# Order of ScalarE's and VectorE's work on the keys in the first unit of a cross attention

## The edit

In the first unit of each cross attention, ScalarE copies out the transposed keys of tile k-1 between the square and the value copy of tile k, where it did so after the value copy of tile k-1; the last tile keeps its place. VectorE makes the low part of tile k-1 after the sum of tile k and ahead of its multiplication. The copy of tile k-1 therefore stands behind the square of tile k in ScalarE's order, where it stood ahead of it. The split of the weights, which comes at the end of each tile's work, no longer has the key copy of its own tile ahead of it. In every unit that attends, the reciprocal of the row sum stands ahead of the copy of the attention output, where it stood behind it. TensorE's and GpSimd's programs are as they were.

```diff
@@ ScalarE, step
                         nc.scalar.activation(sq[:], kbank[k % 2], ACT.Square, scale=HD ** -0.5).then_inc(k_squared, 1)
                         if attends:
                             exponential(n - UNIT_H, k, sbank)
+                        elif k > 0:
+                            place_k(n - 1, hf, k - 1, u)
                         act.wait_ge(v_proj, n + 1)
                         need(act, o_done, UNIT_H * (u - 1))
                         nc.scalar.activation(v[:, hf, k, :], vbank[:], ACT.Copy).then_inc(v_ready, 1)
-                        place_k(n, hf, k, u)
+                        if attends or k == CT - 1:
+                            place_k(n, hf, k, u)
@@ VectorE, step
                             maximum(a, k, sbank)
+                        elif k > 0:
+                            lo_of_k(n - 1, hf, k - 1)
                         dve.wait_ge(k_rstd, n + 1)
...
+                        if attends:
+                            inverse_sum(a, k)
                         if lag:
                             ot_place(a - 1, lb, lhf, lk, obank)
-                        if attends:
-                            inverse_sum(a, k)
-                        lo_of_k(n, hf, k)
+                        if attends or k == CT - 1:
+                            lo_of_k(n, hf, k)
```

## What the kernel has to compute

```python
q = rms_norm((latents @ Wq) per head, q_norm_w)        # 32 heads of 128
k = rms_norm((context @ Wk) per head, k_norm_w)        # 8 key heads of 128
v = context @ Wv
scores = einsum('bhgqd,bhkd->bhgqk', q, k) / sqrt(128) (+ mask)
probs = softmax(scores)
out = einsum('bhgqk,bhkd->bhgqd', probs, v) @ Wo
x = x + out
```

## Baseline

| | |
|---|---|
| time, median of 3 runs | 1559.72 us (1558.2 to 1561.12) |
| profiled execution | 1559.6 us, span 1557.8 us |
| TensorE (PE) busy | 1502.0 us, 96% of the span |
| VectorE (DVE) busy | 879.3 us, 56% |
| ScalarE (ACT) busy | 728.0 us, 47% |
| mean granted TensorE clock | 0.981 |
| first unit of layer 0 | from 92.8 us, its last transposes at 119.3 us |
| first unit of layer 1 | from 839.8 us, its last transposes at 869.0 us |

### One profiled run, no edit

One profiled execution on the slowest core, in us unless ns is written; L12 is line 12 of the kernel. 1 busy time (PEld: TensorE's weight loads), 2 busy tenths in 40 slices (PEclk: granted clock), 3 DMA queues, 4 the chain that ended last, 5 costly groups with the idle time before them and its releaser, 6 DMA issues. The chain is left out here.

```text
span 1557.8 us, 23628 instructions
## 1 busy us (share of the span) xinstructions
PE 1502.0 (96%) x8240; PEld 1272.6 (82%) x8240; DVE 879.3 (56%) x1702; ACT 728.0 (47%) x1359; POOL 312.6 (20%) x498
## 2 busy tenths in 40 slices
PE   8999999999999999979898999999999999998898
PEld 6878888888888888868577788888888888886787
DVE  6734554555545555748575455455555545685665
ACT  4634444544544445636264444444443444562443
POOL 2312221222222221033233221222222211100000
PEclk9999999999999999989999999999999999999899
DMA  8110000000100003356071000000000001242242
GB/s 315 51 65 27 16 28 19 19 25 15 34 18 19 25 13 114 109 184 237 26 272 31 14 15 28 7 20 20 7 27 7 20 20 46 91 154 75 77 167 95
DMA packets 29162, 99.36 MB, mean 64 GB/s; under 512 B 7024, under 2 KB 7536, under 8 KB 23504
## 3 DMA queue, kind: packets, MB, share of 16 engines
q1 hardware_dynamic: 29104, 98.60, 17.7%
HBM read 95.83 MB, written 2.75 MB: 63 GB/s over the span
## 5 line engine op out<-in xcount | busy, mean ns | idle before, releaser
L54 PE MATMUL c0a_kbanks<-c_wkv_lo_r,c_cT_hi 128*128 128x512 f32 x320 | 132.0, 412 | 4.1 <-PEq L455 3.0
L54 PE MATMUL c1a_kbanks<-c_wkv_lo_r,c_cT_hi 128*128 128x512 f32 x320 | 133.2, 416 | 2.4 <-PEq L455 1.2
L56 PE MATMUL c1a_kbanks<-c_wkv_hi,c_cT_lo_r 128*128 128x512 f32 x320 | 126.8, 396 | 0.0
L55 PE MATMUL c1a_kbanks<-c_wkv_hi,c_cT_hi 128*128 128x512 f32 x320 | 126.6, 396 | 0.0
L56 PE MATMUL c0a_kbanks<-c_wkv_hi,c_cT_lo_r 128*128 128x512 f32 x320 | 126.1, 394 | 0.0
L55 PE MATMUL c0a_kbanks<-c_wkv_hi,c_cT_hi 128*128 128x512 f32 x320 | 125.4, 392 | 0.0
L1597 DVE TENSOR_TENSOR g_stage_r<-c0a_ktbank,c0a_kT_hi 128x512 fp32r<-128x512 f32 x64 | 44.3, 692 | 125.1 <-ACT c0a_kT_hi L1515 125.1
L1526 ACT ACTIVATE c1a_p<-c1a_sm,c1a_nmax 128x512 f32<-128x512 f32 x64 | 46.4, 725 | 132.8 <-DVE c1a_nmax L1615 132.8
L1597 DVE TENSOR_TENSOR g_stage_r<-c1a_ktbank,c1a_kT_hi 128x512 fp32r<-128x512 f32 x64 | 44.3, 692 | 113.2 <-ACT c1a_kT_hi L1515 113.2
L1526 ACT ACTIVATE c0a_p<-c0a_sbank,c0a_nmax 128x544 f32<-128x544 f32 x64 | 45.8, 716 | 125.6 <-DVE c0a_nmax L1608 125.6
L1547 ACT ACTIVATE c1a_sq<-c1a_kbanks 128x512 f32<-128x512 f32 x64 | 38.2, 597 | 140.5 <-PE c1a_kbanks L56 140.5
(11 more groups left out here) (484 smaller groups left out, 4212.4 us busy)
## 6 DMA issues: line engine op xcount, KB each, us to landing
c_cT_lo<-in_ctx SPq DMA_DIRECT2D x64, 256.0 KB, 2.5
c_wkv_lo<-in_l_wo SPq DMA_DIRECT2D x16, 1024.0 KB, 4.8
g_stage<-in_l_wq SPq DMA_DIRECT2D x15, 1024.0 KB, 5.4
e_stage<-in_e_w SPq DMA_DIRECT2D x20, 768.0 KB, 4.1
c_wkv_lo<-in_l_wkv SPq DMA_DIRECT2D x8, 1024.0 KB, 7.0
m_stage<-in_mix_ffn SPq DMA_DIRECT2D x10, 768.0 KB, 4.7
c_vlat<-vlat_dram SPq DMA_DIRECT2D x32, 64.0 KB, 1.8
m_tw_lo<-in_mix_out SPq DMA_DIRECT2D x1, 1792.0 KB, 12.7
```

The lines of the kernel that those rows point to most:

```text
L54: nc.tensor.matmul(out, a[0], b[1], start=start, stop=False)
L55: nc.tensor.matmul(out, a[0], b[0], start=False, stop=False)
L56: return nc.tensor.matmul(out, a[1], b[0], start=False, stop=stop)
```

## Timing with the edit

The edit hardly moved the run time (-0.38%).

The changed kernel takes 1551.59 us (median of 7 runs, 1547.83 to 1553.36) against 1556.24 us for the kernel before (7 runs, the three of above and four more, 1555.11 to 1561.12). The ratio is 0.9962, 95% interval 0.9946 to 0.9977: faster by 5.9 us, 3.6 to 8.4. The spans of the two profiled executions are 1557.8 and 1550.7 us, 7.1 us apart.

What follows compares the result with a forecast made beforehand. TensorE was taken to bound both cross attentions once a unit attends, waiting for normalised keys only in first units. Savings of 2.8 + 0.7 + 0.9 + 2.8 = 7.2 us lead from 1559.7 to 1552.5 us, range 1550.8 to 1556.2.

Steps and rivals of the forecast that it cites:

- The exposed chain: First units: tile 3's square starts at its projection's end, saving 2.8 and 0.7 us in layer 1, 0.9 in layer 0.
- The clock: Layer 1's first unit: with the wait cut to about 0.4 us, TensorE's clock no longer drops to 0.53, 2.8 us.
- The reciprocal: Units that attend: moving it ahead of the output copy gives nothing, as queued matmuls leave TensorE waiting 0.2 us per layer.
- The strongest way to the other side: Output copies behind the reciprocal free their bank late in over 120 tiles: 6 us more, near 1561.5; slower's chance 0.02.

## Looking back

### Why the prediction was right in the waits, wrong on the reciprocal and too sure of the clock

The main cause of the faster time is that the last keys of a first unit are no longer normalised late: ScalarE, which works in order, squares them as soon as they are projected and no longer behind the copy of the tile before and, in layer 1, a weight split. In the traces TensorE's wait ahead of their transposes fell from 1.41 to 0.38 us in layer 0 and from 2.88 to 0.38 us in layer 1. The reorder of the keys alone, without the reciprocal, was 6.4 us faster (4.2 to 8.6), and the whole change 5.9 us (3.6 to 8.4) and 5.6 us (3.6 to 7.5). Between runs with the same mean granted clock, the reorder of the keys is worth 4.3 us (3.5 to 5.1), the reciprocal's move 2.5 us (2.0 to 3.0) and both together 7.0 us (6.5 to 7.5).

*The exposed chain: right, with one term slightly too large.* The prediction said that tile 3's square stood behind the transposes and copy of tile 2, and in layer 1 a weight split, and that 0.4 to 0.5 us of wait would stay. For layer 0 it gave 0.9 us; measured 1.03 (from the first square to the next unit's, 25.32 to 24.29 us). For layer 1 it gave 2.8 + 0.7 = 3.5 us; measured between executions both at full clock, 3.31 (27.61 to 24.30 us). The 2.8 us on the last transposes would have left 0.1 us of a 2.88 us wait, against the 0.4 that the prediction itself expected to stay; 0.38 stayed, so this wait gave 2.5. Moving the weight split alone cut layer 1's wait to 1.41 us, layer 0's value, which shows that the split made the difference between the layers.

*The clock: wrong as a gain to be counted on.* The prediction booked 2.8 us because TensorE ran at 0.53 for 5 us behind the 2.88 us wait. That price is right (10.35 against 7.63 us, 2.72 us, for the same instructions), but it is paid only in some executions. Of three traces with this wait, the original, the one with the reciprocal alone moved and a repeat of the unchanged kernel, two have the slow stretch and the repeat does not. Behind none of the seven waits of 1.4 us in the eight traces is there one. The term should have been booked as a chance: one execution of a profile shows that the clock can fall, not that it always does. The timed runs show no gain from it either: 13 runs of the changed kernel had a median clock of 0.983, 55 runs of the kernel before 0.985, so that the two differ by less in time (5.9 and 5.6 us) than at equal clock (7.0). Whether the slightly lower clock is chance stays open. The Trainium skill, "TensorE: Matmul & The Clock Gate", Part 1, says that the window of the activity monitor behind the clock gate is free-running and is not reset when a kernel starts, so that the number of slow matmuls at a kernel's start varies from run to run. The repeat shows such a difference inside a kernel too, with the same wait (2.88 and 2.89 us) and clocks of 0.67 and 1.00 over it and what follows.

*The reciprocal: wrong.* The prediction said that its move gives nothing, since TensorE has matmuls queued between the score and the transposes that need it, and waits there only 0.2 us once a layer. It gives 2.05 us in layer 1 (471.49 to 469.44 us over the units that attend; 2.3 against the 471.75 to 471.80 of three other traces without the move), and with the reciprocal alone moved 2.0 us in the trace (469.48), 1.9 us in time (0 to 3.7), and 2.5 us between runs of equal clock. The step that failed is that the queued matmuls cover the path from the reciprocal over ScalarE's scaling of the probabilities to their transposes. In the first tile of such a unit the scaled probabilities were through 4.52 us after ScalarE began to square the tile's keys, 0.05 us after the weight loads of the key transposes ahead of them, and their own loads came 0.10 us behind those; in the second tile, where the multiplication of the keys ahead of them on VectorE starts 0.08 us earlier (2.72 us after the square, 2.80 in the first), they were through after 4.43 us, before those loads, and nothing waited. With the reciprocal ahead of the output copy it is 4.37 us in the first tile too. That is 0.1 us in that tile of units 2 to 15 (counted from 0), and some hundredths in others, most of them in the last two units. The list of waits shows none of it: it was in the time from square to square, 8.02 us in these tiles against 7.92 in the undisturbed ones. In layer 0, without the mask, nothing changed (486.56 us and 486.60).

*The strongest way to the other side* was that the output copies, now behind the reciprocal, would cost 0.05 us in each of over 120 tiles, for an end near 1561.5 us (its terms, 1559.7 + 6 - 4.4, give 1561.3). The copy does come later (it starts 0.24 us behind the reciprocal's start, where it stood 0.20 ahead), and the next product isn't held up: in the units that attend no step from tile to tile grew by more than 0.04 us in any trace with the reciprocal moved, about what two traces of the kernel before differ by, and the units that attend take 486.56 us in layer 0 with the reciprocal alone moved, as before.

*The sum.* It was 7.2 us: 4.4 of waits, 2.8 of clock, 0 of the reciprocal. What repeats in the traces is 1.03 + 3.31 + 2.05 = 6.4 us, near the 7.0 us that the runs show at equal clock; the clock behind the long wait adds between 0 and 2.7 us in a single execution, and the medians show no gain from it. The two misses pulled opposite ways, 2.05 us that the prediction put at nothing and 2.8 us that it booked and that the medians do not show, so it is luck that 1552.5 us stood close to 1551.59 us. The comparison of times moved too: the kernel before was 1559.72 us in its first three runs and 1556.24 us over seven, so a difference to the first number is larger than the measured change of 5.9 us. With the weight split alone moved, the kernel was timed at most 2.3 us faster, although its trace takes 25.33 us for layer 1's first unit where the repeat of the kernel before takes 27.61 at the same full clock; at equal clock its runs are 2.7 us faster (2.1 to 3.2), as the trace has it. Open is how often the clock falls behind the 2.88 us wait in executions that weren't traced, and why some kernels' runs had a lower mean clock than others'.

### What to carry to other kernels

When an engine works through a prologue in order, put what the next product waits for ahead of copies and splits that nobody waits for yet; the price of the wrong order shows in the unit's last tile, where no other product covers it. Compare the step from one tile to the next over a whole loop: 0.1 us once a unit is under what a list of waits shows and came to 2 us. Before a gain of some tenths of a per cent is read from one pair of spans, cut them into stretches and see whether those that the change doesn't touch moved as well. Where each run has its mean clock, compare runs of equal clock: the medians hid the weight split's 2.7 us, and the comparison at equal clock shows it.

### What the runs showed of the hardware

The stretches outside the attentions, the same instructions each time, took from 538.17 to 546.07 us in eight traces, with the granted clock of the end between 0.95 and 0.98. Most of this is the clock: the end takes 207.51 and 207.58 us at 0.98, 211.12 at 0.96, and 213.02 and 213.04 at 0.95. One kernel's 22 runs on one chip were spread over 8.2 us (1552.1 to 1560.25), more than the whole effect of the change, and their mean clocks went from 0.981 for the slowest to 0.988 for the fastest.

A wait of 1.4 us ahead of the key transposes brought TensorE down to half its clock in none of seven cases; one of 2.9 us did in two executions of three, for 2.7 us of extra time. The length of the wait alone does not decide it. Between the layers, a wait of 2.13 to 2.14 us that follows another of 1.13 or 1.14, with only one group of transposes (0.65 us) in between, starts at a clock of 1.00 in all eight traces; in seven TensorE is at 0.50 behind it, and in one, the repeat of the whole change, at 1.00. The first trace of the kernel before, and that repeat:

```profile
837.52 1.11 PE L540 MATMUL c1q_tbank<-g_ident,c1q_xn 128*128 128x128 f32 x4 [2.14 <-DVE c1q_xn L701]
```

```profile
836.71 0.66 PE L540 MATMUL c1q_tbank<-g_ident,c1q_xn 128*128 128x128 f32 x4 [2.14 <-DVE c1q_xn L701]
```
